# A macaron layer on one core: the last tile of a group's down products moved behind the next transposes, and VectorE's residual adds split around a low part

## The chip, the cores and the metric

The kernel runs on 1 core of one Trainium2 chip. The metric is the device time of the whole kernel in microseconds (us). Before the change it is 253.81 us, the median of 3 runs (253.73 to 254.54).

## What is computed

The input `x` has shape 32 x 256 x 128 in fp32, which is 8192 rows of 128 numbers. Three residual layers follow one another, each behind a layer norm over the 128 features:

```python
x = x + 0.5 * ffn(layernorm(x), w_up, w_down)
x = x + attn(layernorm(x), Wf, Wi, Wh)         # a gated recurrence along the 256 steps
x = x + 0.5 * ffn(layernorm(x), w_up, w_down)

def ternary_linear(x, w):                      # w: sign where |w| > alpha / 2, else 0
    rms = sqrt(sum(x * x)) / sqrt(d)
    return (x / (rms + 1e-8)) @ w_q.T
def ffn(x): return ternary_linear(gelu(ternary_linear(x, w_up)), w_down)   # 128 -> 512 -> 128
```

## The kernel before, in words

The whole of `x` stays in on-chip memory as the tensor `X`. The rows are cut into 64 tiles of 128, and 4 tiles make a group, so there are 16 groups (`groups`). Groups 0 to 15 of the first feed-forward layer have the number F = 0 to 15, those of the second F = 16 to 31 (`LAST` = 31). Between the two layers lies the recurrence over the same 16 groups. Each engine runs an order that is written out by hand, and the engines meet at counting semaphores only.

One feed-forward group goes through these steps:

- GpSimd (POOL) writes the normalised rows `xn` (`norm`, L271 to L280), and takes square roots with a `pow` (`ln_roots`, L242 to L257).
- TensorE (PE) transposes them to `T` (`turn`, L548 to L555).
- ScalarE (ACT) copies `T` to an fp16 high part `xt_hi` (L378). VectorE (DVE) computes the rest `xt_lo` (`low_part`, L823 to L826).
- PE makes the up products in two halves, `up(F, 0)` to the tensor U01 and `up(F, 1)` to U23 (L557 to L575). Each half has four matmuls of 512 columns. There is only one U01 and one U23, so `up(F, part)` waits until `h_low(F - 1, part)` has read the half (L570).
- ACT applies Gelu in place (`gelu`, L401 to L403) and writes the high part `h_hi` (`h_high`, L405 to L409). In a buffer of two, `h_high(F, ...)` waits for the down products of F - 2 (L408).
- DVE writes the low part `h_lo` (`h_low`, L828 to L831), also for each half.
- PE forms `gram(F)` (L577 to L594), the products that give the sum of squares, and `down(F)` (L618 to L632), 32 matmuls to `Y`, 8 for each of the 4 tiles. `gram(F)` waits for both low parts. `down(F)` waits for `ffn_added` of F - 2, since `Y` has two buffers (L623).
- DVE adds the 4 tiles of `Y`, scaled per row, to `X` (`add_ffn`, L851 to L864, called by `finish_ffn`, L908 to L913). It waits for `down_done` of F (L854) and for the scale of the group (`y_ready`, L174 to L179).

For groups with F % 16 up to 10 the scale of `Y` is not computed alone. It rides with the layer norm scale of the group five further on (`rides_with`), and one reciprocal on DVE gives both (`scales`, L789 to L794). In iteration k of DVE's loop this is `scales(0, k + 3)` or `scales(2, q + 3)`, and it is exactly the value that the add of F - 2 in the same iteration needs.

PE's loop over k is `up(k, 0)`, `turn(k + 1)`, `up(k, 1)`, `gram(k - 1)`, `down(k - 1)` (L704 to L709, and L739 to L751 for the second layer). DVE's loop (L950 to L970 and L1006 to L1028) is `low_part(k + 1)`, `h_low(k, 0)`, `scales`, `h_low(k, 1)`, statistics of coming groups (`stats`, `mean_var`, `later_stats`), `finish_ffn(k - 2)`. ACT's loop is `gelu(k, 0)`, the copy to `xt_hi`, `h_high(k, 0)`, `gelu(k, 1)`, `h_high(k, 1)`, `sum_squares(k - 1)`. SyncE stores each group of `X` once `ffn_added` says that its last add is done.

Of the kernel before, what the change touches and what calls it, by code (L numbers as in the profile page):

```python
# [13 lines left out]
TILES = 4  # L14
# [11 lines left out]
def build_macaron(nc, x_in, w_f, w_i, w_h, w_up, w_down, x_out):  # L26
# [4 lines left out]
    groups = tiles // TILES  # L31
# [7 lines left out]
    with ExitStack() as ctx:  # L39
# [69 lines left out]
        LAST = 2 * groups - 1  # L109
# [5 lines left out]
        def down_tile(F, t):  # L115
            return U01[:, t // 2, t % 2 * d:(t % 2 + 1) * d] if F == LAST else Y[:, F % 2, t, :]
# [34 lines left out]
        def cols(g, n=TILES):  # L151
            return slice(g * TILES, g * TILES + n)
# [3 lines left out]
        def rides_with(F):  # L156
            l, k = (0, F) if F < groups else (2, F - groups)
            return (l, k + 5) if k + 5 < groups else None

        def rider(l, g):  # L160
            return None if g < 5 else g - 5 if l == 0 else g - 5 + groups
# [19 lines left out]
        def by_both(n):  # L181
            return groups + 2 <= n <= 2 * groups

        def of_ffn(F):
            return F % groups

        def diagonal_by_max(F):
            return F >= 2 * groups - 4 or F == groups - 2

        def up_within_down(F):  # L190
            return 2 * groups - 4 <= F < LAST
# [345 lines left out]
        def _(pe):  # L537
# [10 lines left out]
            def turn(n):  # L548
                pe.wait_ge(xn_ready, n)
                if by_both(n):  # L550
                    pe.wait_ge(xn_act_ready, 2 * (n - groups - 1))
                pe.wait_ge(xt_taken, n)
                for t in range(TILES):
                    m = pe.transpose(T[:, t * P:(t + 1) * P], xn[:, n % 2, t, :], ident[:])  # L554
                m.then_inc(xt_ready, 1)  # L555

            def up(F, part):  # L557
                n = F if F < groups else F + groups
                if part == 0:
                    pe.wait_ge(xt_taken, n + 1)  # L560
                if F == 0:
                    pe.wait_ge(ternary_done, 1)
                elif F == groups:

                    pe.wait_ge(sig_done, 3 * groups - 4 + 2 * part)
                    pe.wait_ge(cand_done, groups - 1 + part)
                    if part == 1:
                        pe.wait_ge(scan_done, groups - 1)
                else:
                    pe.wait_ge(h_lo_done, 2 * F + part - 1)  # L570
                for c in range(2):
                    f0 = (2 * part + c) * P
                    pe.matmul(U[part][:, c, :], up_w[:, f0:f0 + P], xt_hi[:, F % 2, :], start=True, stop=False)  # L573
                    m = pe.matmul(U[part][:, c, :], up_w[:, f0:f0 + P], xt_lo[:, F % 2, :], start=False, stop=True)  # L574
                m.then_inc(up_ready, 1)  # L575
# [42 lines left out]
            def down(F, rows=range(TILES)):  # L618
                par = F % 2
                if F == 0:  # L620
                    pe.wait_ge(w_halved, 1)
                if 2 <= F < LAST and 0 in rows:
                    pe.wait_ge(ffn_added, F - 1)  # L623
                for t in rows:
                    for c in range(chunks):
                        for part, w in ((h_hi, down_w), (h_lo, down_w_half)):
                            m = pe.matmul(down_tile(F, t), part[:, par, c, t * P:(t + 1) * P], w[:, c, :],  # L627
                                          start=(c == 0 and part is h_hi), stop=(c == chunks - 1 and part is h_lo))
                    if F == LAST and t % 2 == 1:
                        m.then_inc(last_down, 1)  # L630
                if TILES - 1 in rows and F < LAST:
                    m.then_inc(down_done, 1)  # L632
# [71 lines left out]
            for k in range(1, groups):  # L704
                up(k, 0)
                turn(k + 1)
                up(k, 1)
                gram(k - 1)
                down(k - 1)  # L709
            turn(groups + 1)  # L710
            for n in range(3):
                gate(0, n)
# [26 lines left out]
            for k in range(1, groups):  # L739
                if k > 1 and not up_within_down(groups + k - 1):  # L740
                    up(groups + k, 0)
                if k + 1 < groups:
                    turn(2 * groups + k + 1)
                up(groups + k, 1)
                gram(groups + k - 1)
                if up_within_down(groups + k):
                    down(groups + k - 1, range(0, 2))
                    up(groups + k + 1, 0)
                    down(groups + k - 1, range(2, TILES))
                elif k < groups - 1:  # L750
                    down(groups + k - 1)  # L751
            down(LAST - 1, [0])
            last_gram(0)
            last_gram(1)
# [7 lines left out]
        def _(dve):  # L762
# [26 lines left out]
            def scales(l, g):  # L789
                dve.wait_ge(den_done[l], g if l == 0 else g + 1)  # L790
                if rider(l, g) is None:
                    vec.reciprocal(scale[l][:, cols(g), 0], den[l][:, g % 2, :, 0]).then_inc(rstd_done[l], 1)  # L792
                else:
                    vec.reciprocal(scale[l][:, cols(g), :], den[l][:, g % 2]).then_inc(rstd_done[l], 1)  # L794
# [33 lines left out]
            def h_low(F, part):  # L828
                dve.wait_ge(h_hi_done, 2 * F + part + 1)
                vec.scalar_tensor_tensor(out=h_lo[:, F % 2, 2 * part:2 * part + 2, :], in0=h_hi[:, F % 2, 2 * part:2 * part + 2, :],  # L830
                                         scalar=-1.0 / H_SPLIT, in1=U[part][:], op0=ALU.mult, op1=ALU.add).then_inc(h_lo_done, 1)  # L831
# [16 lines left out]
                dve.wait_ge(rms_den_done, alone.index(F) + 1)  # L848
                vec.reciprocal(y_scale[:, F % 4, :], rms_den[:, F % 4, :]).then_inc(y_scale_done, 1)

            def add_ffn(F):  # L851
                y_ready(dve, F)
                if F < LAST:
                    dve.wait_ge(down_done, F + 1)  # L854
                for t in range(TILES):
                    if F == LAST:
                        dve.wait_ge(last_down, t // 2 + 1)
                    xt_ = X[:, of_ffn(F) * TILES + t, :]
                    m = vec.scalar_tensor_tensor(out=xt_, in0=down_tile(F, t), scalar=y_factor(F, t), in1=xt_,  # L859
                                                 op0=ALU.mult, op1=ALU.add)  # L860
                    if F == LAST and t % 2 == 1:
                        m.then_inc(last_added, 1)
                if F < LAST:
                    m.then_inc(ffn_added, 1)  # L864

            def add_scaled_rows():
# [30 lines left out]
            def later_stats(s):  # L897
                room = 0 if s < groups - 9 else 1 if s < groups - 5 else 5 if groups - 4 <= s < groups else 4
                for _ in range(min(room, len(later))):
# [4 lines left out]
                    if t == TILES - 1:  # L904
                        m.then_inc(stats_done[l], 1)
                        mean_var(l, g)

            def finish_ffn(E):  # L908
                if not rides_with(E):
                    scale_y(E)  # L910
                if E == LAST - 2:
                    scale_y(E + 1)
                add_ffn(E)  # L913
# [36 lines left out]
            for k in range(2, groups):  # L950
                if k + 1 < groups:
                    low_part(k + 1)
                h_low(k, 0)
                if 3 < k < groups - 3:
                    scales(0, k + 3)
                h_low(k, 1)
                if k <= 3:
                    scales(0, k + 3)
                if diagonal_by_max(k - 1):
                    sum_squares(k - 1)  # L960
                if k + 5 < groups:
                    stats(0, k + 5)
                    mean_var(0, k + 5)
                if k == groups - 1:
                    finish_ffn(k - 2)
                    candidate(0)
                    later_stats(k)
                else:
                    later_stats(k)
                    finish_ffn(k - 2)  # L970
# [35 lines left out]
            for q in range(1, groups):  # L1006
                s, F = 2 * groups + q, groups + q
                if q == 2:
                    scales(2, q + 2)
                if F < LAST:  # L1010
                    low_part(F + 1)
                h_low(F, 0)
                if 2 < q < groups - 3:
                    scales(2, q + 3)
                if F < LAST:
                    h_low(F, 1)
                    if q == 2:
                        scales(2, q + 3)
                    if diagonal_by_max(F - 1):
                        sum_squares(F - 1)  # L1020
                else:
                    h_low_chunk(0)
                    sum_squares(F - 1)
                    h_low_chunk(1)
                    sum_squares(F)
                later_stats(s)
                if q >= 2:
                    finish_ffn(F - 2)  # L1028
# [19 lines left out]
```

## Time and profile before

The profiled execution took 253.83 us. The span from its first to its last instruction is 252.0 us, and some 1.8 us lie around it. TensorE's granted clock was 0.998 of full speed over the span.

| engine | busy us | share of the span | instructions |
|---|---|---|---|
| PE (matmul) | 240.4 | 95% | 3813 |
| DVE | 231.0 | 92% | 733 |
| ACT | 220.5 | 88% | 526 |
| POOL | 206.0 | 82% | 356 |

The first feed-forward layer fills the span up to about 98 us, the recurrence lies between 98 and 157 us, and the second layer takes the rest. Four engines are nearly full, so the share of busy time alone doesn't say which one sets the time. Instructions of one engine are pipelined: the next starts somewhat ahead of the end that is shown for the last. So the cost of an instruction in a full queue is the distance from its start to the next start. A number in square brackets behind a row is the time that the engine sat idle before it, with what ended that.

### The profile page before, as it was taken

To read this page: it belongs to the slowest core of one execution; us is meant where nothing else is said; L and a number is where in the kernel's file an instruction comes from. 1 tells how busy PE (TensorE), PEld (TensorE's weight loads), DVE (VectorE), ACT (ScalarE), POOL (GpSimd) and SP (SyncE) were. 2 spreads that over 40 slices of the span, in tenths; PEclk is the share of its full clock that TensorE was granted. 3 is DMA by queue.
4 is the path that set the end of the run, shared out by engine and by line. 5 is a ranking of instruction groups with operands and counts; after the bars stand their busy time and mean duration, and the time that the engine had idled before them with its cause. 6 is when DMAs were issued, how large, how long until landed. Compare 5 with 4: busy or idle time off the path is not lost.

```text
span 252.0 us, 9806 instructions
## 1 busy us (share of the span) xinstructions
PE 240.4 (95%) x3813; PEld 172.2 (68%) x3813; DVE 231.0 (92%) x733; ACT 220.5 (88%) x526; POOL 206.0 (82%) x356
## 2 busy tenths in 40 slices
PE   7889999999999999999999998899999999999994
PEld 7658777777777777665545553567778777687773
DVE  3899899999999998999999999797999999998785
ACT  2698999999999999969998988889999999999861
POOL 5799998888888777789999997899998888887133
PEclk9999999999999999999999999999999999999999
DMA  6990000000000000000000000000111211112114
GB/s 191 299 289 8 5 3 3 3 3 4 3 4 3 3 3 3 3 0 4 0 1 0 3 1 0 3 3 3 44 44 44 76 57 44 44 50 81 45 47 125
DMA packets 18078, 9.73 MB, mean 39 GB/s; under 512 B 625, under 2 KB 17905, under 8 KB 18033
## 3 DMA queue, kind: packets, MB, share of 16 engines
q1 hardware_dynamic: 17760, 8.98, 13.1%
q8 instruction: 30, 0.49, 0.8%
q10 hardware_dynamic: 272, 0.13, 0.2%
q14 instruction: 16, 0.12, 0.2%
HBM read 4.92 MB, written 4.19 MB: 36 GB/s over the span
## 4 chain that ended last, share of the span: by engine, by line
PE 48%; DVE 29%; POOL 9%; ACT 7%; issue 6%; DVEq 0%; POOLq 0%; ACTq 0%
PE Y L627 17%; PE U L573 8%; PE G L605 7%; PE U L574 7%; DVE hidden L885 7%; DVE st L903 5%; ACT h_hi L409 4%; POOL xn L278 4%; DVE cand L875 3%; POOL root L248 3%; DVE X L859 3%; PE T L554 3%; DVE mv L786 3%; DVE h_lo L830 3%; PE U L678 2%
## 5 line engine op out<-in xcount | busy, mean ns | idle before, releaser
L830 DVE SCALAR_TENSOR_TENSOR h_lo<-h_hi,U 128x1024 f16<-128x1024 f16 x63 | 76.5, 1215 | 8.4 <-ACT h_hi L409 7.7
L248 POOL TENSOR_TENSOR root<-mv,half 128x12 f32<-128x12 f32 (+1 forms) x31 | 65.0, 2096 | 9.1 <-ACT square_junk L453 8.2
L403 ACT ACTIVATE U<-U 128x1024 f32<-128x1024 f32 x63 | 64.6, 1026 | 8.0 <-PE U L574 7.2
L409 ACT ACTIVATE h_hi<-U 128x1024 f16<-128x1024 f32 x63 | 64.7, 1027 | 1.1
L627 PE MATMUL Y<-down_w,h_hi 128*128 128x128 f16 x496 | 59.6, 220 | 1.6 <-DVE X L859 1.2
L627 PE MATMUL Y<-down_w_half,h_lo 128*128 128x128 f16 x496 | 59.2, 219 | 0.0
L278 POOL TENSOR_SCALAR xn<-X,neg_mean,scale 128x128 f32<-128x128 f32 x122 | 53.8, 456 | 2.0 <-DVE scale L792 1.6
L573 PE MATMUL U<-xt_hi,up_w 128*128 128x512 f16 x128 | 48.6, 380 | 2.8 <-DVE xt_lo L825 1.7
L627 PEld LDWEIGHTS Y<-down_w,h_hi 128*128 128x128 f16 x496 | 47.7, 98 | 4.0 <-DVE X L859 2.5
L627 PEld LDWEIGHTS Y<-down_w_half,h_lo 128*128 128x128 f16 x496 | 48.6, 98 | 0.4
L574 PE MATMUL U<-xt_lo,up_w 128*128 128x512 f16 x128 | 48.5, 379 | 0.0
L605 PE MATMUL G<-h_lo,h_hi 128*64 128x64 f16 x992 | 35.6, 196 | 0.0
L605 PE MATMUL G<-h_hi 128*64 128x64 f16 x992 | 35.5, 196 | 0.0
L605 PEld LDWEIGHTS G<-h_hi 128*64 128x64 f16 x992 | 34.6, 113 | 0.0
L605 PEld LDWEIGHTS G<-h_lo,h_hi 128*64 128x64 f16 x992 | 33.0, 113 | 0.0
L664 PE MATMUL U<-xt,gate_w 128*128 128x512 f32 x66 | 31.2, 594 | 0.3 <-DVE hidden L885 0.3
L554 PE MATMUL T<-ident,xn 128*128 128x128 f32 x188 | 28.8, 276 | 1.5 <-POOL xn L278 1.5
L554 PEld LDWEIGHTS T<-ident,xn 128*128 128x128 f32 x188 | 21.8, 140 | 9.2 <-POOL xn L278 2.6
L903 DVE BATCH_NORM_STATS2 st<-X 128x6 f32<-128x128 f32 x128 | 27.9, 276 | 0.0
L859 DVE SCALAR_TENSOR_TENSOR X<-Y,scale,X 128x128 f32<-128x128 f32 x88 | 24.2, 337 | 0.0
L296 POOL TENSOR_TENSOR inject<-sig_i,cand 128x512 f32<-128x512 f32 x16 | 20.4, 1273 | 4.6 <-DVE cand L875 4.0
L825 DVE SCALAR_TENSOR_TENSOR xt_lo<-T,xt_hi 128x512 f16<-128x512 f32 x32 | 21.7, 679 | 1.3 <-ACT xt_hi L378 1.2
(114 smaller groups left out, 423.5 us busy)
## 6 DMA issues: line engine op xcount, KB each, us to landing
X<-in_L_attn_x SPq DMA_DIRECT2D x16, 256.0 KB, 5.4
out_x<-X SPq DMA_DIRECT2D x14, 256.0 KB, 2.3
out_x<-X SPq DMA_DIRECT2D x3, 128.0 KB, 2.0
up_raw<-in_L_ffn_w_up SPq DMA_DIRECT2D x1, 256.0 KB, 4.3
down_raw<-in_L_ffn_w_down SPq DMA_DIRECT2D x1, 256.0 KB, 4.5
out_x<-X ACTq DMA_DIRECT2D x1, 128.0 KB, 2.1
gate_raw<-in_L_attn_Wh SPq DMA_DIRECT2D x1, 64.0 KB, 3.4
gate_raw<-in_L_attn_Wi SPq DMA_DIRECT2D x1, 64.0 KB, 3.4
```

The lines of the kernel that those rows point to most:

```text
L248: eng.tensor_tensor(root[l][:, g % 2, :, 0:w], mv[l][:, cols(g), 1:1 + w], half[:, :, 0:w], ALU.pow).then_inc(root_done[l], 1)
L278: m = eng.tensor_scalar(xn[:, n % 2, t, :], X[:, c, :], neg_mean[l][:, c:c + 1], rstd(l, c), ALU.add, ALU.mult)
L403: eng.activation(U[part][:], U[part][:], ACT.Gelu, scale=1.0 / XN_SPLIT).then_inc(gelu_done, 1)
L409: eng.mul(h_hi[:, F % 2, 2 * part:2 * part + 2, :], U[part][:], H_SPLIT).then_inc(h_hi_done, 1)
L554: m = pe.transpose(T[:, t * P:(t + 1) * P], xn[:, n % 2, t, :], ident[:])
L573: pe.matmul(U[part][:, c, :], up_w[:, f0:f0 + P], xt_hi[:, F % 2, :], start=True, stop=False)
L574: m = pe.matmul(U[part][:, c, :], up_w[:, f0:f0 + P], xt_lo[:, F % 2, :], start=False, stop=True)
L605: m = pe.matmul(gram_of(F)[n * HALF:(n + 1) * HALF, t, 0:HALF], h_hi[:, F % 2, c, e], right[:, F % 2, c, e], start=False, stop=last and ri ...
L627: m = pe.matmul(down_tile(F, t), part[:, par, c, t * P:(t + 1) * P], w[:, c, :], start=(c == 0 and part is h_hi), stop=(c == chunks - 1 an ...
L830: vec.scalar_tensor_tensor(out=h_lo[:, F % 2, 2 * part:2 * part + 2, :], in0=h_hi[:, F % 2, 2 * part:2 * part + 2, :], scalar=-1.0 / H_SPL ...
L859: m = vec.scalar_tensor_tensor(out=xt_, in0=down_tile(F, t), scalar=y_factor(F, t), in1=xt_, op0=ALU.mult, op1=ALU.add)
L903: m = vec.bn_stats(st[:, l, g % 2, t, :], X[:, g * TILES + t, :])
```

## The change

On PE, the 8 matmuls of the fourth tile of `down(F)` leave their place at the end of iteration F + 1. They are issued in iteration F + 2, behind `turn(F + 3)` and ahead of `up(F + 2, 1)`. This holds for F = 1 to 13 and 17 to 26. `down_done` rises with them.

On DVE, the four adds of F - 2 are split for F - 2 = 2 to 10 and 18 to 26: two come behind `scales`, between `h_low(F, 0)` and `h_low(F, 1)`, and the other two stay where all four were. `ffn_added` rises with the last two.

```diff
+        def last_tile_late(F):
+            return 1 <= F < groups - 2 or groups < F < 2 * groups - 5
...
                 up(k, 0)
                 turn(k + 1)
+                if last_tile_late(k - 2):
+                    down(k - 2, [TILES - 1])
                 up(k, 1)
                 gram(k - 1)
-                down(k - 1)
+                down(k - 1, range(TILES - 1) if last_tile_late(k - 1) else range(TILES))
...
                     turn(2 * groups + k + 1)
+                if last_tile_late(groups + k - 2):
+                    down(groups + k - 2, [TILES - 1])
                 up(groups + k, 1)
...
                 elif k < groups - 1:
-                    down(groups + k - 1)
+                    down(groups + k - 1, range(TILES - 1) if last_tile_late(groups + k - 1) else range(TILES))
...
-            def add_ffn(F):
+            def add_ffn(F, rows=range(TILES)):
                 y_ready(dve, F)
                 if F < LAST:
                     dve.wait_ge(down_done, F + 1)
-                for t in range(TILES):
+                for t in rows:
...
-                if F < LAST:
+                if F < LAST and TILES - 1 in rows:
                     m.then_inc(ffn_added, 1)
...
+            def in_halves(E):
+                return rides_with(E) and E % groups >= 2
+
             def finish_ffn(E):
+                if in_halves(E):
+                    add_ffn(E, range(2, TILES))
+                    return
...
                 h_low(k, 0)
                 if 3 < k < groups - 3:
                     scales(0, k + 3)
+                if in_halves(k - 2):
+                    add_ffn(k - 2, range(2))
                 h_low(k, 1)
...
                 h_low(F, 0)
                 if 2 < q < groups - 3:
                     scales(2, q + 3)
+                if in_halves(F - 2):
+                    add_ffn(F - 2, range(2))
                 if F < LAST:
                     h_low(F, 1)
```

## Rows read from the trace of the kernel before

**Rows 1.** Waits, 176 to 225 us: who waited for whom, total us, times, longest.

```profile
DVE h_lo L830 <- ACT h_hi L409: 1.8, 5, 0.8
...
PEld U L573 <- DVE h_lo L830: 1.3, 5, 0.3
```

**Rows 2.** Chain that ended last, one lap of the first layer: start, us, what.

```profile
59.33 1.22 DVE h_lo L830
...
63.01 1.96 PE Y L627 x32
```

**Rows 3.** Timeline of PE, groups 20 and 21 of the second layer's loop: start us, us, what.

```profile
180.24 0.38 PE L573 MATMUL U<-xt_hi,up_w 128*128 128x512 f16 x1
...
185.53 0.38 PE L573 MATMUL U<-xt_hi,up_w 128*128 128x512 f16 x1
...
186.39 0.60 PE L554 MATMUL T<-ident,xn 128*128 128x128 f32 x4
187.01 0.39 PE L573 MATMUL U<-xt_hi,up_w 128*128 128x512 f16 x1
...
188.11 0.20 PE L605 MATMUL G<-h_hi 128*64 128x64 f16 x2
...
189.22 0.23 PE L627 MATMUL Y<-down_w,h_hi 128*128 128x128 f16 x1
...
191.03 0.38 PE L573 MATMUL U<-xt_hi,up_w 128*128 128x512 f16 x1
```

**Rows 4.** Timeline of DVE, one whole iteration of the second layer.

```profile
183.51 0.68 DVE L825 SCALAR_TENSOR_TENSOR xt_lo<-T,xt_hi 128x512 f16<-128x512 f32 x1
184.11 1.21 DVE L830 SCALAR_TENSOR_TENSOR h_lo<-h_hi,U 128x1024 f16<-128x1024 f16 x1
185.24 0.19 DVE L794 RECIPROCAL scale<-den 128x8 f32<-128x8 f32 x1
185.73 1.22 DVE L830 SCALAR_TENSOR_TENSOR h_lo<-h_hi,U 128x1024 f16<-128x1024 f16 x1 [0.30 <-ACT h_hi L409]
186.87 0.86 DVE L903 BATCH_NORM_STATS2 st<-X 128x6 f32<-128x128 f32 x4
187.77 0.38 DVE L786 BATCH_NORM_AGGREGATE mv<-st 128x2 f32<-128x6 f32 x4
188.06 1.10 DVE L859 SCALAR_TENSOR_TENSOR X<-Y,scale,X 128x128 f32<-128x128 f32 x4
189.07 0.68 DVE L825 SCALAR_TENSOR_TENSOR xt_lo<-T,xt_hi 128x512 f16<-128x512 f32 x1
```

**Rows 5.** Timeline of ACT beside it.

```profile
186.59 1.01 ACT L403 ACTIVATE U<-U 128x1024 f32<-128x1024 f32 x1
...
189.97 1.02 ACT L409 ACTIVATE h_hi<-U 128x1024 f16<-128x1024 f32 x1
```

**Rows 6.** Timeline of DVE, second low parts of iterations 4 and 12, first layer.

```profile
37.75 1.22 DVE L830 SCALAR_TENSOR_TENSOR h_lo<-h_hi,U 128x1024 f16<-128x1024 f16 x1 [0.40 <-ACT h_hi L409]
...
81.71 1.22 DVE L830 SCALAR_TENSOR_TENSOR h_lo<-h_hi,U 128x1024 f16<-128x1024 f16 x1 [0.40 <-ACT h_hi L409]
```

**Rows 7.** Timeline of DVE, a reciprocal ahead of an instruction that doesn't read it.

```profile
75.98 0.20 DVE L794 RECIPROCAL scale<-den 128x8 f32<-128x8 f32 x1
76.10 1.17 DVE L830 SCALAR_TENSOR_TENSOR h_lo<-h_hi,U 128x1024 f16<-128x1024 f16 x1
```

**Rows 8.** Timeline of DVE, a reciprocal ahead of adds that wait for it.

```profile
99.71 0.17 DVE L849 RECIPROCAL y_scale<-rms_den 128x4 f32<-128x4 f32 x1
99.91 1.13 DVE L859 SCALAR_TENSOR_TENSOR X<-Y,y_scale,X 128x128 f32<-128x128 f32 x4
100.95 0.68 DVE L875 SCALAR_TENSOR_TENSOR cand<-U,sig_h 128x512 f32<-128x512 f32 x1
```

**Rows 9.** Timeline of POOL, the last norm tiles ahead of transposes.

```profile
189.21 1.75 POOL L278 TENSOR_SCALAR xn<-X,neg_mean,scale 128x128 f32<-128x128 f32 x4
```

**Rows 10.** Timeline of PE, behind the last group with a tile moved.

```profile
228.30 0.38 PE L573 MATMUL U<-xt_hi,up_w 128*128 128x512 f16 x1 [0.32 <-DVE h_lo L830]
```

## The prediction

> **What bounds the kernel now.** I read the waits first, then the chain of work that ended last, then the timelines of one group on each engine. The waits show no engine that stands idle for long in the second layer: five short waits of PE's weight loads for a low part, 1.3 us in all, and five of DVE for ACT's high part, 1.8 us [rows 1]. The chain of the first layer runs in laps from the second low part on DVE through the statistics and adds to the down products on PE [rows 2]. So the engines hold each other in turn, and the question is which one has the longest queue of work for a group.
>
> PE: from one `up(k, 0)` to the next it is 185.53 - 180.24 = 5.29 us without a stall, and 191.03 - 185.53 = 5.50 with one [rows 3]. The stall lies between the transposes and `up(k, 1)`: that distance is 187.01 - 186.39 = 0.62 and should be some 0.44. The row of the second low part says why: 185.73 + 1.22 = 186.95, and PE goes on 0.06 us later [rows 3, 4]. It can't come much earlier. ACT begins 1.06 us after `up(k, 0)` (186.59 against 185.53), and its second high part ends at 189.97 + 1.02 = 190.99, 5.46 after the same start [rows 3, 5]. The low part then needs 0.02 + 1.22 + 0.06, so `up(k + 1, 1)` can start 6.76 after `up(k, 0)`, while PE wants it at 5.29 + 0.86 + 0.44 = 6.59. PE pays some 0.18 us in every second group: a stalled group gives the next one its slack. In the second layer there are five such stalls [rows 1].
>
> DVE: its iteration takes 189.07 - 183.51 = 5.56 us, of which the gap from the reciprocal to the second low part is 185.73 - 185.24 = 0.49 [rows 4]. Where nothing is waited for, that gap is 0.12 [rows 7]. So DVE's own work is about 5.2 us, 0.1 under PE's.
>
> **The change on PE.** Nothing is added; 8 matmuls move. 32 of them take 191.03 - 189.22 = 1.81 us [rows 3], one tile 0.45. Behind the transposes they push `up(k + 1, 1)` from 6.59 to 7.04 us after the last `up(k, 0)`, past the 6.76 that the low part needs. The stall of 0.18 us goes in all groups concerned, with 0.28 us to spare. What the move delays: `down_done` of F - 2, for which `h_high(F, 0)` waits. The tile is done 0.86 + 0.44 + 0.45 + 0.17 = 1.92 us after `up(F, 0)` started (0.17: what a matmul of 0.22 lasts beyond its share), and ACT is at its Gelu from 1.06 to 2.07 [rows 3, 5]. Nothing is lost. What the move advances: `up(k + 1, 0)` and the transposes follow three tiles instead of four, 0.45 us sooner behind the products ahead. The transposes' data are ready at 189.21 + 1.75 = 190.96, for a start at 191.03 + 0.86 = 191.89 [rows 3, 9], so 0.93 us of slack cover that. `up(k + 1, 0)` itself waits for the first low part, which ends at 184.11 + 1.21 = 185.32 against a start at 185.53 [rows 3, 4]: only 0.21 us are there. The rest must come from DVE being earlier, so **the next bound is DVE**. SyncE's queue is passed by nothing: its stores wait for the second pair of adds, as before.
>
> **The change on DVE.** No arithmetic is added either. Two adds (half of 189.07 - 188.06 = 1.01, so 0.50 us [rows 4]) leave the end of the iteration and stand in the gap ahead of the second low part. The end of the iteration is 0.50 us shorter, and the gap grows to what now stands in it. The adds' scale is the output of the very reciprocal ahead of them. So they wait for its end, where the low part did not. A reciprocal and adds that wait for it are in the trace: 99.91 - 99.71 = 0.20 from start to start, 0.03 more than the reciprocal of 0.17, and four adds from there take 1.04, not 1.01 [rows 8]. The reciprocal here shows 0.19 to 0.20 [rows 4, 7]. I take 0.24 us to the first add and 0.03 for the adds' start from an empty pipeline. The second low part then starts behind a running add and costs 1.13, 0.01 less than behind a wait (1.14 here [rows 4]).
>
> So an iteration loses its old gap and gains 0.24 + 0.03 - 0.01 = 0.26 us. **The old gap decides**: above 0.26 the new order is faster, below it is slower. In the rows above: 5.56 - 0.49 + 0.26 = 5.33 us. PE's floor is 5.29, so DVE sets the pace in the second layer by a little. The wait of the new adds blocks only what is behind them on DVE, the second low part. That starts 0.60 + 1.13 + 0.24 + 0.53 = 2.50 us into an iteration, and `up(k + 1, 1)` follows 1.28 later, at 3.78. PE then needs 1.10 to the gram products, 1.11 to the down products [rows 3] and 1.36 for three tiles, so `up(k + 2, 0)` comes at 7.35. That is 2.02 into the next iteration, against 1.87 from its first low part (0.60 + 1.21 + 0.06). Both move with DVE.
>
> Second layer: from DVE's iteration 20 to 26, six iterations with gaps of 0.49, 0.23, 0.43, 0.23, 0.43 and 0.22, 2.03 us in all (the first one is in [rows 4]). New: 6 x 0.26 = 1.56, so 0.47 us gained. Iteration 19 has no split but gets its input earlier, 0.1 us more. Behind the last moved tile the chain goes through ACT and a low part to an `up` that PE awaits 0.32 us idle [rows 10]. That wait hangs on `up(28, 0)`, which comes earlier with DVE, so PE's share of the tile's deferral is absorbed there. Gain about 0.6 us.
>
> First layer: iterations 4 to 12, nine gaps: the first and the last are 0.60 (0.40 idle behind a reciprocal of 0.20 [rows 6]), five in the middle 0.22 to 0.24, all nine 2.89 us. New: 9 x 0.26 = 2.34, and 0.06 more in iteration 11, where the gap was down to 0.12. Gain 0.5 us. The middle iterations carry a further statistic and are DVE's longest; they lose 0.03 each. The last ones carry the gain. Behind iteration 12 the old order is back, and DVE waits there for ACT, which follows PE. PE follows iteration 11, which has gained less. I count 0.4 us. The recurrence runs in a chain on DVE that is only shifted.
>
> **Sum.** 253.83 - 0.6 - 0.4 = 252.8 us. The profiled execution and the median of 253.81 stand 0.02 apart, so this is the forecast for the median too.
>
> **A page that speaks for more.** In this trace a low part starts 0.12 us behind a reciprocal of 0.20 that it doesn't read [rows 7], while adds that wait for a reciprocal of 0.17 start 0.20 behind it [rows 8]: the own wait costs. The Trainium skill, VectorE: DVE Perf Modes, "The DRAIN you can't avoid", says that the next instruction does not start until the pipe is empty anyway and that a semaphore after each instruction "costs nothing extra". Rows 7 and 8 speak against it here, at this instruction size. It is the first rival.
>
> **The rivals.**
>
> - **The own wait costs nothing.** Then an iteration gains 0.12 to 0.13 us where I have 0.26, less by 0.15 with the adds' start. DVE drops to 5.2 us and PE binds at 5.29. The second layer then gains 5 x 0.18 = 0.9 us at most. The first gains up to 9 x 0.15 more, of which PE and ACT let through perhaps 1.1: 1.5 us. Time 251.5. Against it: rows 7 and 8. Chance 0.15.
> - **The gap is filled and no more.** Each of the two waits ahead of the adds (L852, L854) costs DVE 0.06 us more than the adds in rows 8 show, as PE needs 0.06 from a low part's end to its next start [rows 3, 4]. Over 9 + 7 iterations that is 1.0 us, and the gain is used up: 253.7. For it: eight of the fifteen gaps are 0.22 to 0.24 already, so DVE is nearly full in them. Chance 0.23.
> - **Slower: the split breaks DVE's pipelining.** A start costs 0.08 us less when it overlaps the instruction before (183.51 to 184.11 is 0.60 for a low part of 0.68 [rows 4]). If both the adds and the second low part start only from an empty pipeline, an iteration costs 0.16 more, 5.49 and more. The place is between L794 and L830. It decides from 0.06 more per iteration on, and at 0.16 it costs 16 x 0.16 = 2.5 us against the gain of 1.0: 255.3. Against it: in all rows consecutive DVE instructions without a wait overlap. Chance 0.12.
>
> **How the numbers follow.** The forecast of 252.8 has a chance of 0.50 and by itself spans 252.2 to 253.4: 0.03 us per iteration either way over sixteen. The range goes from the first rival, 251.4, to beyond the second, 254.1, and leaves out the third. A measurement tells about 0.3% from no change, 0.76 us. Below 253.05 lie two thirds of the forecast and the first rival: 0.50. Above 254.57 lies most of the third: 0.09. The rest is 0.41.
>
> **What would show it.** In the changed trace: no 0.62 between the transposes and `up(k, 1)`, but the 8 matmuls and then `up` at about 0.89 behind the transposes' start; from reciprocal to the first add 0.24, from there to the second low part 0.53; DVE iterations of 5.33 in the second layer and longer than before in iterations 7 to 9 of the first; fewer waits of DVE for ACT, and PE waiting for low parts by some 0.04 per group. I am wrong if the reciprocal costs 0.12 or 0.40 ahead of the adds, if the second low part still waits for ACT, or if PE idles ahead of the moved tile.

## The result and the profile after

| | median us | lowest to highest | runs |
|---|---|---|---|
| before | 253.81 | 253.65 to 254.54 | 7 |
| changed | 252.99 | 252.55 to 253.32 | 7 |

The ratio is 0.996, with a 95% interval of 0.9949 to 0.9972. That is 0.7 to 1.3 us less, with 1.0 forecast. The profiled execution of the changed kernel has a span of 250.9 us against 252.0.

The timeline of PE in the changed kernel, one group of the second layer (start us, us, what). Its lines answer to [rows 3]:

```profile
185.31 0.38 PE L576 MATMUL U<-xt_hi,up_w 128*128 128x512 f16 x1
...
186.17 0.60 PE L557 MATMUL T<-ident,xn 128*128 128x128 f32 x4
186.60 0.22 PE L630 MATMUL Y<-down_w,h_hi 128*128 128x128 f16 x1
...
187.05 0.38 PE L576 MATMUL U<-xt_hi,up_w 128*128 128x512 f16 x1
...
188.14 0.20 PE L608 MATMUL G<-h_hi 128*64 128x64 f16 x2
...
189.25 0.23 PE L630 MATMUL Y<-down_w,h_hi 128*128 128x128 f16 x1
...
190.60 0.38 PE L576 MATMUL U<-xt_hi,up_w 128*128 128x512 f16 x1
```

Between the transposes and `up(k, 1)` there were 0.62 us, of which 0.18 were a stall. Now there are 0.88 us, and all of them are work: four transposes and the eight matmuls of the moved tile. The group takes 190.60 - 185.31 = 5.29 us, and the next ones take the same. Before, groups of 5.29 and 5.50 alternated.

The timeline of DVE in the changed kernel, the iteration of [rows 4]:

```profile
183.19 0.68 DVE L832 SCALAR_TENSOR_TENSOR xt_lo<-T,xt_hi 128x512 f16<-128x512 f32 x1
183.79 1.21 DVE L837 SCALAR_TENSOR_TENSOR h_lo<-h_hi,U 128x1024 f16<-128x1024 f16 x1
184.91 0.20 DVE L801 RECIPROCAL scale<-den 128x8 f32<-128x8 f32 x1
185.15 0.61 DVE L866 SCALAR_TENSOR_TENSOR X<-Y,scale,X 128x128 f32<-128x128 f32 x2
185.67 1.21 DVE L837 SCALAR_TENSOR_TENSOR h_lo<-h_hi,U 128x1024 f16<-128x1024 f16 x1
186.80 0.87 DVE L910 BATCH_NORM_STATS2 st<-X 128x6 f32<-128x128 f32 x4
187.70 0.38 DVE L793 BATCH_NORM_AGGREGATE mv<-st 128x2 f32<-128x6 f32 x4
188.00 0.58 DVE L866 SCALAR_TENSOR_TENSOR X<-Y,scale,X 128x128 f32<-128x128 f32 x2
188.49 0.69 DVE L832 SCALAR_TENSOR_TENSOR xt_lo<-T,xt_hi 128x512 f16<-128x512 f32 x1
```

The first add starts 0.24 us behind the reciprocal, and the second low part 0.52 behind the first add, with no wait for ACT in front of it. The iteration takes 5.30 us.

The waits of the changed kernel, 175 to 224 us (who waited for whom, total us, times, longest), against [rows 1]:

```profile
DVE h_lo L837 <- ACT h_hi L412: 0.8, 1, 0.8
ACT U L406 <- PE U L577: 0.5, 1, 0.5
...
PE U L576 <- DVE h_lo L837: 0.3, 1, 0.3
```

Five waits of PE's weight loads for a low part have become one of its matmuls, and five of DVE for ACT have become one. Those that are left stand in the first groups of the layer, ahead of the steady pace.

The first layer is another case. In its groups 8 to 11 the stall of [rows 3] was absent before: from the transposes to `up(k, 1)` it was 0.44 us. PE waited at the down products instead, for adds of DVE. The waits of the kernel before, 53 to 75 us:

```profile
PEld Y L627 <- DVE X L859: 1.3, 4, 0.6
```

In the changed kernel this wait is gone from the same stretch. But DVE's iterations 7 to 9 still take 5.49 us, and PE now waits for the low parts. The end of DVE's first low part and PE's `up(10, 0)` in the changed kernel:

```profile
63.18 1.22 DVE L837 SCALAR_TENSOR_TENSOR h_lo<-h_hi,U 128x1024 f16<-128x1024 f16 x1
...
64.34 0.22 PE L630 MATMUL Y<-down_w_half,h_lo 128*128 128x128 f16 x1
64.54 0.38 PE L576 MATMUL U<-xt_hi,up_w 128*128 128x512 f16 x1
```

`up(10, 0)` starts 0.20 us behind the matmul ahead of it, where 0.06 would do. So DVE sets the pace here before and after.

To compare traces I take distances between the same instructions, since the first 21 us vary by themselves: `up(2, 0)` starts between 20.92 and 21.91 us over the traces of this study, behind the same code. "First" is from `up(2, 0)` to `up(15, 0)`, "recurrence" on to `up(16, 0)`, "second" on to `up(29, 0)`, "tail" from there to the end of ScalarE's last issue of a store, 2.5 us before the end of the span.

| kernel | first | recurrence | second | tail |
|---|---|---|---|---|
| before | 71.56 | 64.39 | 71.18 | 21.13 |
| changed | 71.06 | 64.40 | 70.38 | 21.14 |
| PE's tile alone | 71.58 | 64.40 | 71.20 | 21.13 |
| VectorE's split alone | 71.67 | 64.40 | 71.40 | 21.13 |
| changed, wait covered | 70.20 | 64.39 | 70.38 | 21.13 |
| changed, one statistic more | 71.23 | 64.40 | 70.47 | 21.12 |
| before, one statistic more | 71.67 | 64.40 | 71.19 | 21.13 |
| changed, three adds first | 71.32 | 64.40 | 70.73 | 21.13 |
| second layer alone | 71.57 | 64.41 | 70.38 | 21.14 |
| wait covered, split carried on | 69.55 | 64.46 | 70.36 | 21.14 |

The change gains 0.50 us in the first layer and 0.80 in the second, and the rest is only shifted. The sum of 1.30 is more than the 1.1 us between the two spans, because in the changed kernel's trace `up(2, 0)` came 0.26 later.

### The profile page after: what moved, and what is told of

It is laid out like the page before. It is cut to its first block, busy times and chain, and to the rows that moved or that the text cites. A ratio compares the mean times of both kernels' runs of the same rounds, so it can differ in the third digit from the quotient of the medians.

```text
span 250.9 us, 9824 instructions
## 1 busy us (share of the span) xinstructions
PE 240.1 (96%) x3813; PEld 173.7 (69%) x3813; DVE 231.3 (92%) x733; ACT 220.5 (88%) x526; POOL 206.0 (82%) x356
## 4 chain that ended last, share of the span: by engine, by line
DVE 43%; PE 36%; POOL 9%; issue 6%; ACT 5%; DVEq 0%; POOLq 0%; ACTq 0%
PE Y L630 11%; DVE h_lo L837 9%; DVE hidden L892 6%; DVE X L866 6%; PE U L576 6%; PE G L608 6%; DVE st L910 5%; PE U L577 5%; DVE mv L793 4%; POOL xn L281 4%; DVE cand L882 3%; POOL root L251 3%; PE T L557 3%; DVE st L786 3%; DVE xt_lo L832 2%
## 5 line engine op out<-in xcount | busy, mean ns | idle before, releaser
L630 PE MATMUL Y<-down_w,h_hi 128*128 128x128 f16 x496 | 62.1, 220 | 0.2 <-DVE X L866 0.2
L630 PE MATMUL Y<-down_w_half,h_lo 128*128 128x128 f16 x496 | 61.7, 219 | 0.0
L866 DVE SCALAR_TENSOR_TENSOR X<-Y,scale,X 128x128 f32<-128x128 f32 x88 | 25.9, 341 | 0.6
```

## The experiments

The theory: before the change, PE and DVE each lost time at the other's low parts. The moved tile takes PE's wait away, the split takes DVE's, and the pace is then the longer of the two queues of work, in the second layer 5.29 us on PE and 5.30 on DVE. The adds' wait for their own reciprocal is a real cost in DVE's queue. The rivals: one of the two parts is the whole gain; the own wait costs nothing; the later second low part makes PE wait.

**Each part alone.** The tile alone:

```diff
             def in_halves(E):
-                return rides_with(E) and E % groups >= 2
+                return False
```

> Only the fourth tile of the down products is moved on PE; VectorE's four adds stay together as before. My theory (both sides pace together, PE at 5.29 and VectorE at 5.30 us a group): the second low part starts 5.48 us after up(k,0), the adds end 3.35 later, and up(k+2,0) needs the next first low part, 1.87 into the iteration: 10.70 us for two groups, 5.35 each in the second layer against 5.40 before and 5.30 in the full change. So about half of the gain: 253.4 us. Rival, the tile on PE is the whole gain: 5.30 a group and 253.0 us. Rival, the split is the whole gain: 253.8 us.

Measured: 254.05 us against 253.99 of before, measured beside it, ratio 1.000 (0.9989 to 1.0011). The whole gain is gone, and my 253.4 was wrong. The timelines of DVE and then PE in this run show why:

```profile
200.43 1.21 DVE L837 SCALAR_TENSOR_TENSOR h_lo<-h_hi,U 128x1024 f16<-128x1024 f16 x1
...
201.53 0.22 PE L630 MATMUL Y<-down_w_half,h_lo 128*128 128x128 f16 x1
201.79 0.38 PE L576 MATMUL U<-xt_hi,up_w 128*128 128x512 f16 x1
```

The stall between the transposes and `up(k, 1)` is gone here too. It has moved to `up(k, 0)`: that follows three tiles instead of four and now meets the first low part, which ends at 200.43 + 1.21 = 201.64. PE's last matmul ahead started at 201.53 and the next could have followed 0.06 later, at 201.59. It came at 201.79. DVE's iterations still alternate between 5.30 and 5.50. My loop of 5.48 + 3.35 + 1.87 had the right path and one wrong term. From the low part's end to `up(k, 0)` it is 0.15 us, not the 0.06 seen ahead of `up(k, 1)` [rows 3, 4]. With 0.15 the loop is 10.79 for two groups, what before needed.

The kernel before shows the same 0.15, which I had overlooked. Its first low part of the next iteration:

```profile
189.67 1.21 DVE L830 SCALAR_TENSOR_TENSOR h_lo<-h_hi,U 128x1024 f16<-128x1024 f16 x1
```

It ends at 190.88, and `up(22, 0)` starts at 191.03 [rows 3]. In the groups behind it in this layer the distance is the same. So PE had no room left at `up(k, 0)` in the steady pace before the change, and a tile less ahead of it could only turn into waiting.

The split alone:

```diff
         def last_tile_late(F):
-            return 1 <= F < groups - 2 or groups < F < 2 * groups - 5
+            return False
```

> Only VectorE's adds are split; PE's order is that of before. My theory: PE still meets the second low part too late, 5.48 + 1.28 + 4.00 = 10.76 us for two groups, 5.38 each in the second layer against 5.40 before; in iterations 7 to 10 of the first layer 5.50 as in the full change. A small gain: 253.6 us. Rival, the split is the whole gain: 253.0 us. Rival, the tile on PE is the whole gain: 253.8 us.

Measured: 254.62 us, ratio 1.0022 (1.001 to 1.0033), so slower. DVE and PE in its second layer:

```profile
196.00 0.20 DVE L801 RECIPROCAL scale<-den 128x8 f32<-128x8 f32 x1
196.24 0.61 DVE L866 SCALAR_TENSOR_TENSOR X<-Y,scale,X 128x128 f32<-128x128 f32 x2
196.84 1.22 DVE L837 SCALAR_TENSOR_TENSOR h_lo<-h_hi,U 128x1024 f16<-128x1024 f16 x1
...
197.50 0.60 PE L557 MATMUL T<-ident,xn 128*128 128x128 f32 x4
198.12 0.39 PE L576 MATMUL U<-xt_hi,up_w 128*128 128x512 f16 x1
```

The 0.62 between transposes and `up(k, 1)` are back (198.12 - 197.50): 196.84 + 1.22 = 198.06, and PE goes on 0.06 later. The pace is 5.39, as expected. What I had missed is the entry: in the first split iteration of a layer the second low part is pushed behind two adds and comes later once, and PE has nothing to cover that. `up(21, 0)` to `up(22, 0)` takes 5.75 us there against 5.50 before. Nothing gives it back. By the distances the run loses 0.11 us in the first layer and 0.22 in the second. The medians are 0.63 apart, and the interval reaches from 0.25 to 0.84; the rows account for 0.33.

So both rivals of the kind "one part is the whole gain" fall. Alone, the parts give 0.0 and -0.6 us by the medians; together 0.8. By the distances it is 0.0, -0.3 and +1.3.

**What the own wait costs.** One of the statistics is put in front of the waiting adds:

```diff
                 if in_halves(k - 2):
+                    if k + 5 < groups:
+                        stats(0, k + 5, [0])
+                    else:
+                        later_stats(k, 1)
                     add_ffn(k - 2, range(2))
```

with the same in the second layer, and one statistic less at the old place.

> The changed kernel, with the first of the iteration's four row statistics put between the reciprocal and the first two adds, so that the adds' wait for the reciprocal falls behind other work. My theory: the wait costs 0.12 us and the start from an empty pipeline 0.03, so an iteration of VectorE falls from 5.30 to about 5.17. In the second layer PE's 5.29 then binds and nothing is gained; in iterations 7 to 10 of the first layer 5.50 falls to 5.35, 0.6 us: 252.4 us. Rival, the own wait costs nothing (the next instruction waits for the pipeline anyway): the time of the changed kernel, 253.0. Rival, the later second low part makes PE wait: above 253.0.

Measured: 252.25 us, ratio to before 0.9919 (0.9903 to 0.9936). DVE in the first layer, iteration 9:

```profile
63.26 0.20 DVE L801 RECIPROCAL scale<-den 128x8 f32<-128x8 f32 x1
63.37 0.25 DVE L786 BATCH_NORM_STATS2 st<-X 128x6 f32<-128x128 f32 x1
63.53 0.60 DVE L866 SCALAR_TENSOR_TENSOR X<-Y,scale,X 128x128 f32<-128x128 f32 x2
64.03 1.22 DVE L837 SCALAR_TENSOR_TENSOR h_lo<-h_hi,U 128x1024 f16<-128x1024 f16 x1
```

The adds start 0.27 us behind the reciprocal where they started 0.24 behind it, and a whole statistic is done in that time. The iterations fall from 5.49 to 5.32 in this stretch and from 5.30 to 5.13 where nothing else holds DVE. So the own wait with the start behind it costs 0.17 us. The second layer stays at 70.38: with DVE 0.17 us lighter its pace is still 5.30, so there it is PE's own work that binds. The first layer gains 0.86 us. The rival by which the wait costs nothing falls. The Trainium skill, VectorE: DVE Perf Modes, "The DRAIN you can't avoid", says of a chain of eight copies that the semaphore "costs nothing extra". Adds that wait for a short reciprocal don't agree with it here: 0.17 us in each iteration. The two adds last 0.6 us together and the reciprocal 0.2; long instructions, one after another, were not tried here.

**How full DVE was.** One more statistic of a constant tile stands behind the reciprocal, in the changed kernel and in the one before:

```diff
+                if 4 <= k <= 12:
+                    vec.bn_stats(spare[:, k, :], ident[:])
```

with the same in the second layer.

> The changed kernel with one additional statistic of a constant tile (about 0.22 us of VectorE) behind the reciprocal in each of the 18 split iterations. It also covers the adds' wait, so an iteration grows by about 0.22 - 0.15 + 0 = 0.07 to 0.1 us against 5.30. My theory, VectorE sets the pace in both layers: 0.08 x 16 = 1.3 us more, 254.2. Rival, PE sets the pace and VectorE has slack: 253.0. Rival, the wait of the adds costs nothing, so that the statistic comes in full: 0.2 x 16 = 3.2 us more, 256.2.

> The kernel before with one additional statistic of a constant tile (0.17 us of VectorE) in the gap behind the reciprocal, in iterations 4 to 12 of both layers. My theory: before the change the gap was a wait for ScalarE's high part, 0.22 to 0.60 us where 0.12 is needed, so the statistic is hidden in the second layer (pace 5.40 against a work of 5.2 + 0.17) and costs 0.1 in each of the iterations 7 to 10 of the first: 0.4 us, 254.4. Rival, VectorE set the pace in the second layer before too: 0.17 x 16 = 2.7 us, 256.6.

Measured: 252.8 us (252.6 to 253.15) in the changed kernel, ratio to before 0.9949 (0.9929 to 0.9969), and 254.17 us in the one before, ratio 1.0013 (1.0002 to 1.0023). The changed kernel's iterations grow by 0.02, from 5.30 to 5.32, and not by the 0.08 expected. Its DVE rows show both terms:

```profile
195.59 0.20 DVE L802 RECIPROCAL scale<-den 128x8 f32<-128x8 f32 x1
195.70 0.24 DVE L1034 BATCH_NORM_STATS2 spare<-ident 128x6 f32<-128x128 f32 x1
195.86 0.59 DVE L867 SCALAR_TENSOR_TENSOR X<-Y,scale,X 128x128 f32<-128x128 f32 x2
196.37 1.21 DVE L838 SCALAR_TENSOR_TENSOR h_lo<-h_hi,U 128x1024 f16<-128x1024 f16 x1
```

The statistic takes 195.86 - 195.70 = 0.16 us and stands in time that the adds would have waited. That fits 0.17 for the wait, and it says little on who sets the pace. My expectation for this run was weak: the work was meant to load DVE and fell into the one free place. By the distances the run is 0.26 us longer than the changed kernel; the medians, 252.8 and 252.99, don't resolve that. In the kernel before, the second layer's distance is 71.19 against 71.18. The old gap was there a wait for ACT, as [rows 4] say, and had room for 0.16 us. The first layer's grows by 0.11, where I had 0.4: in iterations 7 to 9 DVE's 5.49 to 5.50 become 5.52, which is 0.03 and not the 0.1 that I had put for each. The rival by which DVE set the pace there before, 256.6 us, falls.

**How much room the second low part has.**

```diff
-                    add_ffn(k - 2, range(2))
+                    add_ffn(k - 2, range(3))
```

with the same in the second layer, and `range(3, TILES)` at the end of the iteration.

> The changed kernel with three of the four adds between the two low parts and one behind. My theory: the sum of an iteration stays 5.30, the second low part starts 0.25 later, and the moved tile leaves 0.28 us to spare on PE: the time of the changed kernel, 253.0 us. Rival, the later second low part makes PE wait by the 0.25 or a part of it: up to 0.25 x 16 = 4 us more, and 5.4 us a group or more.

Measured: 253.37 us (253.06 to 254.07), ratio to before 0.9986 (0.9974 to 0.9998), against 0.996 for two adds. My 253.0 is missed. The distances are 0.26 and 0.35 us longer, so the slack of 0.28 that the prediction had for `up(k, 1)` was not there in full. It was counted from the end of ACT's high part, but behind a split the second low part starts later than that, when DVE's queue gets to it. In the changed kernel the low part of iteration 20 ends at 185.67 + 1.21 = 186.88 and `up(21, 1)` starts at 187.05, 0.17 behind it, where 0.06 would do: 0.11 us are to spare. The third add moves the low part by 0.25, and in the first such iteration of each layer one group of PE takes 5.45 us, 0.15 too much: as with the split alone, the low part that comes later costs once. Behind that the pace of the second layer is 5.30 in all groups but one. There DVE stood 0.13 us without a named cause ahead of one add at 205.03, and PE lost 0.17 there. What that was stays open.

**One layer alone.**

```diff
-            return 1 <= F < groups - 2 or groups < F < 2 * groups - 5
+            return groups < F < 2 * groups - 5
...
-                return rides_with(E) and E % groups >= 2
+                return rides_with(E) and E >= groups + 2
```

> The change in the second feed-forward layer alone; the first keeps the order of before. My theory: the layers gain apart, 0.8 us in the second and 0.5 in the first, with the recurrence between them only shifted: 253.2 us, its pace in the second layer 5.30. Rival, the gain of one layer needs the other: 253.8 or 253.0.

Measured: 253.07 us, ratio 0.997 (0.9959 to 0.9982). The second layer's distance is 70.38, that of the full change, and the first's 71.57, that of before. The layers gain apart.

**Carrying it on.** With the wait covered, the largest step left in the first layer behind `up(4, 0)` was `up(14, 0)` to `up(15, 0)`, 5.91 us. The split stops at iteration 12 there, since the groups beyond compute their scale alone. The next kernel splits iterations 13 and 14 too:

```diff
+                if k in (groups - 3, groups - 2):
+                    scale_y(k - 2)
+                    later_stats(k, 1)
+                    add_ffn(k - 2, range(2))
```

with the other two adds of these groups at the end of the iteration.

> The changed kernel with the covered wait, and the split carried on to iterations 13 and 14 of the first layer (adds of groups 11 and 12, again with one statistic between their reciprocal and the adds). My theory: behind iteration 12 the old order lets VectorE's end of the iteration fall behind, and PE pays 0.6 us ahead of up(15,0), since four adds and five statistics stand behind a second low part that ScalarE holds until 5.48 us after up(13,0). With the split PE goes at its 5.30: 0.6 us less than the kernel with the covered wait, 251.7 us. Rival, the step is ScalarE's alone (its loop is 5.29 us there): the same time as with the covered wait, 252.25.

Measured: 251.05 us (250.84 to 251.71), ratio to before 0.9901 (0.9883 to 0.9918). The second low part of iteration 13 with the wait covered, and then in this kernel:

```profile
85.41 1.22 DVE L837 SCALAR_TENSOR_TENSOR h_lo<-h_hi,U 128x1024 f16<-128x1024 f16 x1 [0.56 <-ACT h_hi L412]
...
88.12 1.13 DVE L866 SCALAR_TENSOR_TENSOR X<-Y,y_scale,X 128x128 f32<-128x128 f32 x4
89.16 0.68 DVE L832 SCALAR_TENSOR_TENSOR xt_lo<-T,xt_hi 128x512 f16<-128x512 f32 x1
```

```profile
85.01 0.59 DVE L866 SCALAR_TENSOR_TENSOR X<-Y,y_scale,X 128x128 f32<-128x128 f32 x2
85.52 1.21 DVE L837 SCALAR_TENSOR_TENSOR h_lo<-h_hi,U 128x1024 f16<-128x1024 f16 x1
...
88.34 0.68 DVE L832 SCALAR_TENSOR_TENSOR xt_lo<-T,xt_hi 128x512 f16<-128x512 f32 x1
```

The 0.56 us of waiting for ACT are filled with adds and a statistic that stood behind the low part, and the next iteration begins at 88.34 instead of 89.16. PE's step falls from 5.91 to 5.30, and the first layer's distance by 0.65; the recurrence takes 0.07 more. So the step is not ScalarE's alone. The medians of this version and the one with the wait covered are 1.2 us apart, more than the 0.6 that the rows show, and their intervals against before overlap: the 0.6 rests on the rows. This version is faster than both kernels.

## Why the prediction was right

The forecast was 252.8 and the median is 252.99. That the two are so close is in part luck: by the distances the layers gain 1.30 us, not 1.0, and the start of `up(2, 0)`, which varies by 1 us over the traces, came 0.26 later in the changed one. The steps stand one by one as follows.

- **PE's stall.** Right in the second layer: the 0.18 us are gone, and in the steady pace no new wait stands in their place. Of "all groups concerned" it was not right. In groups 8 to 11 of the first layer the stall was not there; PE waited for adds, and now waits for low parts.
- **`up(k + 1, 0)` is only 0.21 us away from its low part, so DVE is the next bound.** Right for the tile without the split, and it matters more than the prediction had it: this wait eats the whole gain of the tile. The prediction took 0.06 us from the low part's end to this start, in its 0.60 + 1.21 + 0.06; it is 0.15, and of the 0.21 us only 0.06 was room.
- **The gap's content.** 0.24 from the reciprocal to the first add was forecast and measured, 0.53 and 0.52 from there to the low part. The break-even of 0.26 us was 0.03 too high: the whole iteration came to 5.30, not 5.33, and in iterations 7 to 9 of the first layer it stayed at 5.49 to 5.50 instead of growing. The term that was mis-sized is the start from an empty pipeline, 0.03 us from [rows 8]. Two and two adds take 0.52 + 0.49 = 1.01 us, what four took before [rows 4].
- **The second layer.** Forecast 0.6, measured 0.80. Six iterations at 0.03 are most of the difference. That DVE sets the pace there "by a little" was wrong: with DVE lightened by 0.17 us the layer took the same time.
- **The first layer.** Forecast 0.4, measured 0.50 by distances, but with two errors that cancel in part. DVE's iterations 4 to 12 gained 0.75 us, which is the 0.5 of the sum and nine times 0.03. Behind iteration 12, 0.25 of it was lost, where I had taken off 0.1. "The last ones carry the gain" was wrong: iterations 4 and 6 gained 0.56, the last two 0.20.
- **The recurrence and the tail are only shifted.** Right to 0.01 us.
- **The rival "the own wait costs nothing".** Refuted by the covered wait: 0.17 us in each iteration of DVE that nothing else holds.
- **The rival "the gap is filled and no more".** No additional 0.06 appeared at the adds. Filling alone did happen, in the run with the split alone: without the tile on PE a later low part is paid at once.
- **The slower rival.** Refuted by the rows: two adds take 0.52 from start to start of what follows, and the second low part 1.13, both overlapped.

## What to carry to other kernels

When two engines wait for each other in alternation, find for each wait the latest start that it allows and the earliest that its input can have. A move that widens one window can just shift the stall to the next wait in that engine's queue, so it needs its counterpart on the other engine. An instruction that waits for the one just ahead of it on the same engine leaves a hole in the queue even when nothing else is late; put an independent instruction of that length between them.

## What the runs showed of the hardware

- On DVE, adds that waited for the reciprocal of 0.20 us just ahead of them started 0.24 us behind it. With a statistic of 0.16 us between, they started 0.27 us behind it, and DVE's iteration, with the same work in it, was 0.17 us shorter.
- PE's restart behind a wait was not one number. `up(k, 1)` started 0.06 us behind the end of the low part that it waited for, `up(k, 0)` 0.15 us behind it (201.64 to 201.79), and the waits of the latter before the change show the same. The matmuls ahead are not the reason: in the changed kernel `up(k, 1)` too follows down products, and where it waited in the first layer it started 0.06 us behind its low part. Ahead of `up(k, 0)` there are two waits in the queue, ahead of `up(k, 1)` one. Whether that is the cause was not tried.
